# A four-layer graph network on one core: look-ups moved behind POOL's additions, a bias copied by ScalarE instead of a second product, a key row through memory, and no barrier between layers 0 and 1

**Trace summary.** How to read it: one execution, slowest core, us unless ns; L and a number is a source line. 1 busy time by engine, 2 the same in 40 slices (tenths; PEclk the granted TensorE clock), 3 DMA queues, 4 the chain that set the end, 5 groups by cost and what they waited for, 6 DMA issues and landing times.

```text
span 2780.0 us, 28864 instructions
## 1 busy us (share of the span) xinstructions
PE 2290.1 (82%) x9582; PEld 1197.5 (43%) x9582; DVE 1806.6 (65%) x3856; ACT 1008.9 (36%) x1735; POOL 1135.8 (41%) x869
## 2 busy tenths in 40 slices
PE   8999999999999689996076766739998898389786
PEld 4455555555555345453031211214444553254465
DVE  7999888888878861445753433544567658557753
ACT  2354545454555432210432322321121132265553
POOL 2766654455675724301645665620210201233222
PEclk9999999999999889998587988869999697599898
DMA  7333443333343435325744645670210202222221
GB/s 245 99 103 105 118 121 120 104 118 108 108 111 104 129 95 167 104 76 165 206 139 134 175 131 155 153 222 10 67 48 27 73 1 74 75 71 69 57 57 53
DMA packets 214547, 298.62 MB, mean 107 GB/s; under 512 B 100006, under 2 KB 100501, under 8 KB 213018
## 3 DMA queue, kind: packets, MB, share of 16 engines
q1 hardware_dynamic: 108186, 213.98, 25.7%
q0 software_dynamic: 106240, 83.12, 12.1%
HBM read 171.66 MB, written 160.65 MB: 120 GB/s over the span
## 4 chain that ended last, share of the span: by engine, by line
PE 56%; DVE 20%; issue 7%; POOL 6%; DMA 5%; ACT 5%; SPq 1%; POOLq 0%; DVEq 0%; ACTq 0%
PE bank L2031 8%; PE bank L320 8%; PE bank L1010 7%; PE bank L304 5%; POOL arena L1624 4%; PE bank L2627 3%; PE bank L296 3%; PE bank L990 2%; PE bank L311 2%; DMA arena<-y_table,ids 2%; DVE st L642 2%; POOL arena L1102 2%; PE bank L312 2%; PE bank L2510 2%; DMA x_table<-arena 2%
## 5 line engine op out<-in xcount | busy, mean ns | idle before, releaser
L1102 POOL DMA_INDIRECT arena<-x_table,idd x120 | 152.0, 1267 | 648.2 <-DVE arena L2297 157.1
L1678 PE MATMUL bank<-arena 125*125 125x512 f32 x360 | 207.5, 709 | 108.6 <-DMA arena<-y_table,ids 103.7
L2031 PE MATMUL bank<-arena 128*125 128x512 f32 x640 | 293.7, 614 | 1.4 <-DVE Md L2251 0.7
L304 PE MATMUL bank<-arena 128*125 128x512 f32 x640 | 285.2, 599 | 8.6 <-DMA ident<-ident_in 8.6
L1624 POOL DMA_INDIRECT arena<-y_table,ids x180 | 229.6, 1276 | 153.1 <-DMA y_table<-arena 101.0
L320 PE MATMUL bank<-arena 128*125 128x512 f32 x640 | 278.5, 593 | 2.1 <-ACT arena L517 1.8
L1852 DVE SCALAR_TENSOR_TENSOR arena<-arena,v,bank 125x512 f32<-125x512 f32 x180 | 134.3, 746 | 188.1 <-PE bank L1678 180.0
L811 POOL TENSOR_TENSOR arena<-arena,rowv 125x512 f32<-125x512 f32 x80 | 99.5, 1278 | 315.4 <-DVE arena L725 201.7
L1018 ACT ACTIVATE arena<-bank 128x500 f32<-128x500 f32 (+1 forms) x210 | 114.6, 589 | 279.3 <-PE bank L962 145.4
L1010 PE MATMUL bank<-arena 128*125 128x512 f32 x480 | 208.8, 593 | 0.0
L1729 ACT ACTIVATE bank<-arena 125x512 f32<-125x512 f32 x180 | 107.6, 600 | 267.5 <-DVE arena L1852 262.4
(11 more groups left out here) (404 smaller groups left out, 4417.4 us busy)
## 6 DMA issues: line engine op xcount, KB each, us to landing
y_table<-arena SPq DMA_DIRECT2D x36, 896.0 KB
p_table<-arena SPq DMA_DIRECT2D x25, 896.0 KB
z_table<-arena SPq DMA_DIRECT2D x25, 896.0 KB
x_table<-arena SPq DMA_DIRECT2D x25, 896.0 KB
arena<-x_cols SPq DMA_DIRECT2D x20, 1000.0 KB, 6.4
arena<-x SPq DMA_DIRECT2D x20, 896.0 KB
out<-arena SPq DMA_DIRECT2D x20, 896.0 KB
x_by_src<-arena SPq DMA_DIRECT2D x5, 896.0 KB
```

The source lines that it names most:

```text
L304: i = nc.tensor.matmul(b[0:P, :], xT[:, k, j * P:(j + 1) * P], W1r[:, k, :], start=k == 0, stop=k == KC - 1)
L1102: nc.gpsimd.indirect_dma_start(out=dst, out_offset=None, in_=table, in_offset=bass.IndirectOffsetOnAxis(ap=idx, axis=0), bounds_check=limi ...
L1678: nc.tensor.matmul(bank[t % RING1][0:P, :], Ss[:, t, :], V1[:, t, :], start=False, stop=True, skip_group_check=True).then_inc(P_sum, 1)
L2031: i = nc.tensor.matmul(b[0:P, :], fT[:, k, j * P:(j + 1) * P], W[:, k, :], start=k == 0, stop=k == KC - 1)
```

**Timings so far.**

| what | value |
|---|---|
| median of 3 runs | 2782.85 us (2775.96 to 2785.20) |
| the profiled execution | 2781.79 us, span 2780.0 us |
| granted TensorE clock, mean over the span | 0.898 |
| busy: PE, DVE, ACT, POOL | 2290.1, 1806.6, 1008.9, 1135.8 us |
| chain that ended last: PE, DVE, POOL, DMA, ACT | 56%, 20%, 6%, 5%, 5% |
| node loop (to the end of PE's work in it) | about 1030 us |
| layer 0 of the edges' rows, then layer 1 | to 1298, then from there on |

**Task.**

```
x = layernorm(x + sage_conv(sage_conv(x)))          # layer 0: two convolutions, mean over the edges
x = layernorm(x + ten steps of edge diffusion(x))   # layer 1
x = layernorm(x + (attention over edges, then a feed-forward))  # layer 2
x = layernorm(x + (equivariant convolution))        # layer 3
```

**Patch.**

**POOL's order.** The look-ups and the scatters of the records move from the end of POOL's step to the place between A's additions and B's work. The scatters move one step earlier, with DVE's block, which is cut in three: ranks in step 12 ahead of the z tiles, sources ahead of z tile 2, columns ahead of z tile 3. The compares of sources move from ahead of the z tiles in steps 2 to 7 to the places ahead of z tiles 2 and 3 in steps 2 to 11. The hardware loop is gone: all steps are written out.

**The feed-forward bias.** PE's second pass is gone. In step 0 DVE adds the two bias rows (`ffn_b`, spread over the partitions by two more loads); in each step ScalarE copies the sum into the four banks (`bias_rows`), behind its rows T and, in steps 2 and 3, ahead of them. PE waits for the four copies and accumulates onto them.

**The source keys.** SP writes the source column of the sorted records as a row in memory (2500 elements of four bytes), and later loads that row into all partitions in the place of `Ss`. One comparison of DVE makes `Ss` of it in place.

**No barrier** between layers 0 and 1, and POOL's source gathers no longer wait for `Ss`.

**Totals.** They are made group by group from the scaled `Ss` against a column of ones, and the ratios follow per group; the reciprocal waits for one exponential less.

```diff
-        LOOP_START, LOOP_END = 8, NG - 6
-        COUNTED = {(1, 0): (0, 1, 14), (1, 1): (0, 14, ET), (2, 1): (1, 1, 8), (3, 1): (1, 8, 11), (4, 1): (1, 11, 14),
...
+        LOOP_START = LOOP_END = NG - 8
+        COUNTED = {(1, 0): (0, 1, 14), (1, 1): (0, 14, ET), (2, 2): (1, 1, 4), (2, 3): (1, 4, 7), (3, 2): (1, 7, 8),
...
+        COUNTED.update({(t - 8, 3): (1, t, t + 1) for t in range(14, ET)})
...
+            for dst, r in ((ffn_b, R_LN1B), (ffn_b2, R_L2B2)):
+                sp.dma_start(dst, rows[r].partition_broadcast(P)).then_inc(s_rows, 16)
...
-                for j in range(TG):
-                    nc.tensor.matmul(bs[j][0:P, :], ones4[32 * j:32 * j + 2, :], w2x4[32 * j:32 * j + 2, 1, :],
-                                     start=False, stop=True).then_inc(NR_ps, 1)
+                pe.wait_ge(ffn_rows, 4 * nL + 4)
+                for j in range(TG):
+                    nc.tensor.matmul(bs[j][0:P, :], f1T[32 * j:32 * j + 32, :], w2x4[32 * j:32 * j + 32, :],
+                                     start=False, stop=True, skip_group_check=True).then_inc(NR_ps, 1)
...
+            def bias_rows():
+                if isinstance(s, int) and s == LAG["L"]:
+                    act.wait_ge(wp_rdy, 2)
+                for j in range(TG):
+                    act.wait_ge(NR_sb, st_.count("b_f", j) - (len(RB) - 1))
+                    nc.scalar.activation(st_.bank("b_f", j)[0:P, :], ffn_b, ACT.Identity).then_inc(ffn_rows, 1)
...
+            if isinstance(s, int) and 1 <= s <= 7:
+                pool_look_up(pool, 6 * s - 6, min(6 * s, 2 * ET))
+            if isinstance(s, int) and s in RECORDS:
+                pool_records(pool, *RECORDS[s])
             if has(s, "B"):
...
-        def end_phase(eng, c):
-
-            eng.drain().then_inc(phase_end, 1)
-            c.ph += 1
-            eng.wait_ge(phase_end, 4 * c.ph)
...
+        def dve_source_matrix(dve, c, q, key, S):
+
+            nc.vector.tensor_copy(ck[:, q, 0:ET], S[:, :, 0])
+            link(dve, c, nc.vector.tensor_copy(ck[:, q, ET:NB], S[:, :, P - 1]))
+            nc.vector.tensor_tensor(S, S, b3(key, P), ALU.is_equal)
...
-        RECORDS = {LOOP_END + k: (10 * k, 10 * k + 10) for k in range(4)}
+        RECORDS = {LOOP_END + 1 + k: (10 * k, 10 * k + 10) for k in range(4)}
...
+            with nc.allow_non_contiguous_dma(reason="the source keys of sorted records as a row"):
+                sp.dma_start(src_row[0], RSd[:, Q_SRC]).then_inc(rec_back, 16)
...
+            sp.wait_ge(R_sb, jobs0_done("z", EG - 1))
+            sp.wait_ge(rec_back, 16 * 7)
+            sp.dma_start(Ss, src_row[0].rearrange("(t f) -> t f", f=P).partition_broadcast(P)).then_inc(rec_back, 16)
...
             targets(0)
-            pool.wait_ge(R_sb, c.r + EG)
...
+            def group_totals(g):
+                pe.wait_ge(w1_rdy, g + 1)
...
+                for j in range(TG):
+                    q = nc.tensor.matmul(totals[g][:, j:j + 1], Ss[:, TG * g + j, :], ones[:, 0:1], start=j == 0,
+                                         stop=True, skip_group_check=True)
+                q.then_inc(totals_rdy, 1)
```

More of the change, by code:

```diff
@@ L208, in node_steps @@
                 k = st_.end
-            lo, hi = LOOP_START // 2, LOOP_END // 2
-            with eng.Fori(lo, hi) as i:
-                kk = k
-                for par in range(2):
-                    st_ = Step(i * 2 + par, kk)
-                    st_.shift = {"t": i * (2 * FULL_T) - 2 * FULL_T * lo, "r": i * (2 * FULL_R) - 2 * FULL_R * lo}
-                    step(st_, i * 2 + par, par)
-                    kk = st_.end
-            n = hi - lo
-            k = {"t": k["t"] + 2 * FULL_T * n, "r": k["r"] + 2 * FULL_R * n}
             for s in range(LOOP_END, STEPS):
@@ L536, in act_step @@
                                          scale=rs[:, 0, j:j + 1], bias=nb[:, 0, j:j + 1]).then_inc(A["t"], 1)
+            if has(s, "L") and not rows_first:
+                bias_rows()
             def root_of_squares():
@@ L649, in stats, with in_gap @@
                 nc.vector.tensor_scalar_add(sr[:, q, 0, :], mv[:, q, :, 1], EPS).then_inc(S[sc], 1)
+            def in_gap(place):
+                count_pass(place)
+                if isinstance(s, int) and s == LOOP_END:
+                    dve_records(dve, c, place)
             def z_tiles(part, j0):
@@ L1575, in gnn_kernel @@
         Y1_0 = 2 * TG * EG
-        totals = bank[4][0:P, 0:ET]
-        totals_rdy, TOT0 = s_end, 2
+        totals = [bank[4 + 2 * (g % 2)][0:P, TG * g:TG * (g + 1)] for g in range(EG)]
+        totals_rdy, TOT0 = s_end, 1
         BM = at(2500, [ET, 32], P)
@@ L2941, in step @@
                     sp.dma_start(w32s[:, :], w32).then_inc(s_w1, 16)
[L2942 removed]
+                if isinstance(s, int) and s == LOOP_END + 5:
                     sp_records_back(sp)
```

145 lines of the change are left out of this document (67 added, 78 removed).

**Forecast.** PE's own work and two stretches of stall were taken to bound the node loop, POOL's gather queue the layer change; -13.6 + 2.3 + 0.4 - 14.4 - 6.2 - 8 = -39.5 gave 2742 us, range 2727 to 2762.

**Effect.** New time over old: 0.989, so faster.

The changed kernel takes 2754.92 us (median of 4 runs, 2741.79 to 2760.31), the kernel before 2784.02 (4 runs beside them); the ratio is 0.989, with an interval of 0.986 to 0.992. The profiled execution took 2756.26 us with a span of 2754.4, 25.6 us under the span of before. The forecast of 2742 us, 39.5 won, had the sign right and the size too high by a third: the time lies in the range stated for all cases (2727 to 2762), but above that of the main case (2730 to 2752). The 2755.6 of rival (a) lies close by luck and not for its reason: the copies are in time in 15 of the 20 steps that have them, and the loss sits in two places that the sum had at nothing or next to it.

A forecast was written before the change was run, and what follows sets the result against it.

The forecast's parts named there:

- main case: Whole kernel: all terms of the sum hold, 2742 us, own range 2730 to 2752; chance 0.62.
- rival (a): Node loop: ScalarE's bias copies come late for PE's feed-forward product, that gain lost throughout, 2755.6 us; chance 0.14.
- two places that the sum had at nothing or next to it: Up to the start of step 4, forecast -0.5 us; layer 0 up to its last boundary products, with the key row, 0.

**What to carry to other kernels.**

A transfer is not hidden because the engine above it is busy. It is hidden when no transfer that runs beside it is on somebody's path, so follow the transfers issued behind it, from another engine's queue too, to the engine that waits for them. When work is put on an idle engine, look at what stands ahead of it in that engine's program in every variant of the step, the first and last ones above all, for the gain per step is multiplied in the middle and lost at the ends. Small operations beside a busy neighbour can cost what the neighbour's instruction costs, as most of DVE's did beside POOL's additions: place them by time, not by count.

**What the hardware showed beside.**

- Most small DVE operations take 0.2 us alone and about 1.2 beside POOL's additions of 125x512 (1.24 each); a few waited for a row of four (5.17, 6.08). Reciprocals and the aggregates of row statistics did not wait there (0.15 to 0.17). Beside POOL's tensor-scalar operations the records' operations took 0.2 to 0.6, and beside its indirect DMAs in the node loop no operation of 125x4 took over 0.6.
- A wait of 2.5 us on PE left its clock alone in four of five cases and was followed by 1.7 us of longer work in the fifth; waits of 1.99 in step 3 were followed by 1.7 us more in some profiles and by none in others. A wait of 3.2 was followed by 1.9 us more, and one of 5.9 by 2.2. In the rows of PE's longer waits, the same eight matmuls at L328 took 1.14 us behind 1.18 and 1.99, and 2.08 behind 4.17 and 6.56.
- 2500 writes of four bytes from DRAM to DRAM, 10 KB in all, held up gathers that another engine issued behind them, at a cost of 9.1 us (8.3 against the kernel with the row written last), and of 15.5 when they were doubled.
